# A fused attention and mixture-of-experts kernel: schedule constants, the root of the layer norm, and eight more split down products

## The chip, the cores and the metric

The kernel runs on all 8 cores of one Trainium2 chip. Each core takes 4 of the 32 sequences; nothing is exchanged between cores. The metric is device time in microseconds (us) of the slowest core. Each core has a matrix engine (TensorE, PE in the profile), VectorE (DVE), ScalarE (ACT), GpSimd (POOL) and queues that issue transfers (SP's is the one used in the main loop).

## What is computed

Cut to what matters, per sequence of 256 tokens with 128 features:

```python
xn = (x - mean) / sqrt(var + 1e-5)
q, k, v = rope(xn @ Wq.T + bq), rope(xn @ Wk.T + bk), xn @ Wv.T + bv   # 16 heads of 8
attention = softmax(q k^T / sqrt(8)) v, then @ Wo.T + bo
# experts: the first half of the sequences' tokens per core is tile 0, the rest tile 1
scores = sigmoid(xn @ router.T)                  # 32 experts in 4 groups of 8
groups: sum of the two best of each, the best two groups stay; of them the best four experts
weights = 2.5 * scores of the four / their sum
y = sum_e weight_e * ((silu(xn @ gate_e) * (xn @ up_e)) @ down_e) + shared expert
out = x + attention + y
```

All experts are computed for all tokens and weighed, with a weight of zero where not chosen.

## The kernel before, in words

Every instruction is placed by hand; each engine runs its own list in order and waits on semaphores. A core's 1,024 tokens are two tiles of 512. The front part normalises x (8 blocks of 128 tokens, shared between ScalarE and VectorE by `OWN`), turns the blocks on TensorE (`turn_x`), splits the result into a rounded part and a rest (so that three fast products give the accuracy of a slow fp32 one), projects k, q, v and the router's logits of tile 0, and routes tile 0. Warm-up products (`warm`) on zeros fill TensorE's waits.

The main loop runs over steps `s` from -2. In it lie 32 attention half-groups `p = s` (scores for the maxima, `maxima` on VectorE, which are then turned by `turn_max` and sent by SP's `put_max`), and, `BACK` = 5 steps later, the scores again with exponentials on ScalarE and products with V (`values`, every other step). Between them lie 34 expert units `m`: 17 kinds (16 pairs of experts and the shared one, kind 0) for each tile. A unit is `gate` (three products into GB), `tanh` on ScalarE, `gated` on VectorE, `up` (three products into UB), `times_up` on VectorE, then for pairs `weighted` on GpSimd and `down` on TensorE into YB. `UNIT_SKIPS` lists steps without a unit. Steps below are numbered by `s`; unit, weigh, part and down steps follow from the lists at the head of `program`.

A `down` product is one fp32 product of two instructions, except for units from `PARTED[0]` to `PARTED[1]`: there ScalarE rounds the hidden values (`round_hidden`), GpSimd makes the rest (`rest_hidden`), and three fast instructions replace the two slow ones. Their down weights are rounded and split at the steps of `PART_DOWN` (`round_down`, `rest_down`) into the halves of K4 and Q4 that the first half of attention has left.

Expert weights are split three steps ahead of their unit (`split_expert`, ScalarE then GpSimd). Routing of tile 1 runs on VectorE between loop steps, at the steps of `ROUTE_LATE`: `open_route`, `first_eight`, `group_mask`, `first_four`, then `weigh_chosen` on GpSimd and `share_out`. Each routing operation waits on the last through the semaphore `routed`. The weights go out to memory (`keep_weights`, SP) and come back broadcast (`spread`, SP, 512 KB for two units).

The rotated q and k of tile 1 are spilled and loaded back by SP in the stacked layout (`spill_out`, `load_stack`, one transfer per head row of each of K4 and Q4; the steps are `SPILL` and `LOAD`). Attention at step 16 (`PSTEPS // 2`) waits for all eight loads (`stack_in`). SP's list within a step is: `put_max`, `keep_weights`, `spread`, `spill_out` and `load_stack`, `store`.

GpSimd's order within a step is `split_expert`, rope and rests of tile 1, `weighted`, `rest_hidden`, `rest_down`.

Of the kernel before, what the change touches and what calls it, by code (L numbers as in the profile page):

```python
# [14 lines left out]
P = 128  # L15
# [54 lines left out]
PARTED = 19, 31  # L70
PARTED_SLOTS = 3
PART_LAG = 2
PART_DOWN = {21: (3, 3), 22: (4, 7), 23: (8, 11), 24: (12, 15)}
# [24 lines left out]
def program(nc, x, moe_w, attn_w, wo_w, biases, router_b, table, out):  # L98
# [17 lines left out]
    assert all(ORDER[m][0] and 3 <= ORDER[m][1] < KINDS - 1 for m in range(MU) if parted[m])  # L116
# [70 lines left out]
    with ExitStack() as stack:  # L187
# [51 lines left out]
        OTn = sb("OTn", [P, L])  # L239

# [45 lines left out]
        dve = sem("dve")  # L286
        var_done = sem("var_done")
# [61 lines left out]
        part_of = lambda X, a, b: X[:, a // 4, a % 4 * 128:(b % 4 + 1) * 128]  # L349
# [9 lines left out]
        OWN = (((0,), (1, 2, 3)), ((4, 5), (6, 7)))  # L359

# [3 lines left out]
        def _(sp):  # L364
# [68 lines left out]
            for s in STEPS:  # L433
# [16 lines left out]
                for n in range(2):  # L450
                    if s == SPILL[n]:
                        spill_out(n)
                    if LOAD[n] <= s < LOAD[n] + GH:
                        load_stack(n, s - LOAD[n])
# [7 lines left out]
        def _(pe):  # L462
# [200 lines left out]
            def down(m):  # L663
# [11 lines left out]
                if parted[m]:  # L675
                    pe.wait_ge(wd2_done, 1 + sorted(PART_DOWN).index(next(s for s in PART_DOWN if PART_DOWN[s][0] <= e <= PART_DOWN[s][1])))
                    pe.wait_ge(c2_done, part_rank[m] + 1)
                    product(YB[:, :], part_of(K4, e, e), part_of(Q4, e, e), c1[part_rank[m] % PARTED_SLOTS],
# [11 lines left out]
            turn_x(0)  # L690
            pe.wait_ge(wa1_done, 1)
# [35 lines left out]
        def _(act):  # L727
# [4 lines left out]
            def normalise(i):  # L732
                for a in OWN[i][0]:
                    last = act.activation(xn[:, a, :], x_all[:, a, :], ACT.Identity, scale=rstd[:, a:a + 1], bias=shift[:, a:a + 1])
                last.then_inc(xn_done[0], 1)
# [71 lines left out]
            def round_down(s):  # L807

                a, b = PART_DOWN[s]
                act.wait_ge(s_done, PSTEPS // 2)  # L810
                act.activation(part_of(K4, a, b), wd[:, a:b + 1, :].rearrange("p e c -> p (e c)"), ACT.Copy).then_inc(wd1_done, 1)
# [426 lines left out]
```

## Time and profile before

| | us |
|---|---|
| median of 3 runs | 168.76 (168.20 to 170.49) |
| the profiled execution | 169.86 |
| span of its slowest core (core 3) | 168.2 |
| spans of its other cores | 163.7 to 166.9 |

Busy time in the span of core 3: TensorE 148.0 us (88%), VectorE 114.5 (68%), GpSimd 92.1 (55%), ScalarE 90.3 (54%). A busy TensorE is not one at its peak, and a share over the whole span hides that the stages have different limits; the rows are therefore read stage by stage.

### The profile page before, as it was taken

What the parts mean: (1) busy time and instruction counts of PE and PEld (TensorE: products, weight loads), DVE (VectorE), ACT (ScalarE), POOL (GpSimd) and SP (SyncE); (2) the same over time, 40 slices, a digit from 0 to 9 for tenths busy, and PEclk for the clock granted to TensorE, in tenths of its full rate; (3) what the DMA queues carried; (4) which work ended last, traced back from release to release, by engine and by line L of the source; (5) the groups of instructions that cost most, each with busy time, mean ns of one, the idle gap of its engine ahead of it and who ended that gap; (6) DMA issues with size and microseconds to landing.
All of it is one profiled execution on the core that took longest, in us unless ns stands there. A gap on an engine that the chain in (4) does not pass through costs nothing.

```text
span 168.2 us, 3644 instructions; the slowest of 8 cores (163.7 to 168.2 us)
## 1 busy us (share of the span) xinstructions
PE 148.0 (88%) x967; PEld 91.0 (54%) x967; DVE 114.5 (68%) x270; ACT 90.3 (54%) x156; POOL 92.1 (55%) x97
## 2 busy tenths in 40 slices
PE   6867989799789987978599999998999999999991
PEld 5655857565434533443255555554667566676550
DVE  0372978877795789897555869696897966554312
ACT  3055689366743442745634455649575566755520
POOL 2104544566999963406431353467997768867600
PEclk9969999999999999999969999999999999999998
DMA  3899500001994878543240035040521713000001
GB/s 104 208 257 329 216 4 10 0 1 29 245 286 100 217 182 310 145 133 86 69 125 2 28 98 124 7 125 1 129 74 55 189 46 86 5 0 0 0 4 62
DMA packets 7879, 17.20 MB, mean 102 GB/s; under 512 B 2020, under 2 KB 2788, under 8 KB 7732
## 3 DMA queue, kind: packets, MB, share of 16 engines
q1 hardware_dynamic: 7428, 16.41, 35.3%
q10 hardware_dynamic: 432, 0.56, 1.2%
q8 instruction: 9, 0.15, 0.4%
q14 instruction: 10, 0.08, 0.2%
HBM read 14.63 MB, written 2.23 MB: 100 GB/s over the span
## 4 chain that ended last, share of the span: by engine, by line
PE 49%; DVE 19%; DMA 9%; issue 9%; SPq 7%; ACT 3%; POOL 1%; DVEq 1%; ACTq 0%; POOLq 0%
PE MB L609 7%; PE YB L681 6%; DVE MX L1084 6%; PE MSB L589 4%; SPq L391 4%; PE UB L470 4%; DMA x_all<-x 3%; PE UB L472 3%; PE UB L471 3%; PE GB L470 3%; PE GB L472 3%; PE GB L471 3%; DMA Q<-NM 2%; PE MB L466 2%; DMA Q<-spill 2%
## 5 line engine op out<-in xcount | busy, mean ns | idle before, releaser
L939 POOL TENSOR_TENSOR chain<-chain,WB 128x512 f32<-128x512 f32 x32 | 40.9, 1285 | 17.3 <-DVE chain L1129 17.1
L1084 DVE TENSOR_REDUCE MX<-MSB 128x4 fp32r<-128x1024 f32 x32 | 39.0, 1220 | 3.4 <-PE MSB L589 3.4
L789 ACT ACTIVATE PT<-MSB 128x1024 f32<-128x1024 f32 x32 | 32.7, 1021 | 12.5 <-PE MSB L594 9.1
L1119 DVE SCALAR_TENSOR_TENSOR chain<-chain,GB 128x512 f32<-128x512 f32 x27 | 18.5, 686 | 21.1 <-ACT chain L805 20.9
L805 ACT ACTIVATE chain<-GB 128x512 f32<-128x512 f32 x27 | 16.1, 596 | 29.9 <-PE GB L472 29.9
L681 PE MATMUL YB<-chain,wd 128*128 128x512 f32 x42 | 22.1, 624 | 1.9 <-POOL chain L939 1.9
L589 PE MATMUL MSB<-K,Q 24*128 24x256 f32 x128 | 16.1, 324 | 7.4 <-DVE MX L1084 3.7
L589 PEld LDWEIGHTS MSB<-K,Q 24*128 24x128 f32 x128 | 9.9, 183 | 20.4 <-issue 20.4
L470 PE MATMUL GB<-xs,wm 128*128 128x512 f32 x34 | 18.4, 542 | 1.7 <-ACT chain L803 0.9
L1129 DVE SCALAR_TENSOR_TENSOR chain<-chain,UB 128x512 f32<-128x512 f32 x27 | 18.6, 688 | 2.0 <-PE UB L472 1.9
L898 POOL TENSOR_TENSOR wm<-stage,wm 128x256 fp32r<-128x256 f32 x12 | 8.9, 738 | 17.8 <-ACT wm L730 17.7
L470 PE MATMUL UB<-xs,wm 128*128 128x512 f32 x34 | 16.6, 489 | 0.6 <-DVE chain L1126 0.4
L609 PE MATMUL MB<-PT,V 128*9 128x256 f32 x256 | 16.8, 380 | 0.1
L594 PE MATMUL MSB<-Q,K 25*128 25x256 f32 x128 | 16.1, 328 | 0.0
L472 PE MATMUL UB<-xs,wm 128*128 128x512 f32 x34 | 13.7, 402 | 0.0
L471 PE MATMUL UB<-xs,wm 128*128 128x512 f32 x34 | 13.6, 400 | 0.0
L472 PE MATMUL GB<-xs,wm 128*128 128x512 f32 x34 | 13.5, 396 | 0.0
L466 PE MATMUL MB<-PT 128*128 128x256 f32 x26 | 10.2, 575 | 3.6 <-DVE var L1143 2.0
L471 PE MATMUL GB<-xs,wm 128*128 128x512 f32 x34 | 13.3, 393 | 0.0
L934 POOL TENSOR_TENSOR qk<-chain,qk 128x512 fp32r<-128x512 f32 x9 | 11.7, 1295 | 2.1 <-ACT qk L822 2.1
L681 PEld LDWEIGHTS YB<-chain,wd 128*128 128x128 f32 x42 | 7.6, 195 | 7.5 <-issue 6.4
L466 PEld LDWEIGHTS MB<-PT 128*128 128x128 f32 x26 | 7.7, 303 | 5.7 <-issue 4.0
(161 smaller groups left out, 259.6 us busy)
## 6 DMA issues: line engine op xcount, KB each, us to landing
WB<-wide SPq DMA_DIRECT2D x32, 256.0 KB, 4.3
stage<-moe_w SPq DMA_DIRECT2D x2, 768.0 KB, 13.7
spill<-qk SPq DMA_DIRECT2D x6, 256.0 KB, 4.0
wd<-moe_w SPq DMA_DIRECT2D x1, 1088.0 KB, 14.5
Q<-NM SPq DMA_DIRECT2D x64, 1.0 KB
K<-spill SPq DMA_DIRECT2D x4, 192.0 KB
Q<-spill SPq DMA_DIRECT2D x4, 192.0 KB
WB<-moe_w SPq DMA_DIRECT2D x1, 640.0 KB, 10.4
```

The costliest lines, as they stand in the source:

```text
L466: pe.matmul(MB[:, 0:L], still[:, 0:P], still, start=True, stop=True)
L470: pe.matmul(out, w1, x1, start=start, stop=False)
L471: pe.matmul(out, w2, x1, start=False, stop=False)
L472: return pe.matmul(out, w1, x2, start=False, stop=stop)
L589: most = pe.matmul(MSB[:, e, n * L:(n + 1) * L], Q4[r:r + ROWS, g, c + n * P:c + (n + 1) * P], K4[r:r + ROWS, g, c:c + L], start=True, sto ...
L609: last = pe.matmul(MB[QUAD * j:QUAD * j + HV, 0:L], V[:, b * QB + kb, GH * g + j, :], PT[:, u % 2, j // 2, c:c + L], start=(kb == 0), stop ...
L681: pe.matmul(YB[:, :], wd[:, e], chain[:, m % CHAIN, :], start=first_of, stop=last_of).then_inc(d_done, 1)
L789: act.activation(PT[:, u % 2, hp, :], MSB[:, 2:4, :].rearrange("p e c -> p (e c)"), ACT.Exp, scale=1.0 / float(np.sqrt(np.float32(HD)))).t ...
L939: pool.tensor_tensor(chain[:, m % CHAIN, :], chain[:, m % CHAIN, :], WB[:, wide_slot(m), routed_rank[m] % 2, :], ALU.mult).then_inc(c_done, 1)
L1084: v.tensor_reduce(place, MSB[:, 0:2, :].rearrange("p e (q c) -> p e q c", q=QB), AX.X, ALU.max, negate=True).then_inc(mx_used, 1)
L1119: v.scalar_tensor_tensor(ch, ch, 1.0, GB[:, :], ALU.add, ALU.mult).then_inc(a_done, 1)
L1129: v.scalar_tensor_tensor(ch, ch, 0.5, UB[:, :], ALU.mult, ALU.mult).then_inc(b_done, 1)
```

## The change

- Root. VectorE's chain from the statistics to the reciprocal root is reordered (the difference of the halves' means is taken first, with its own semaphore `diff_done`; halving the mean moves behind the variance) and the correction after ScalarE's root `s` of `v` is 0.5/s + s * 1/(2v), whose 1/(2v) does not need the root. Four dependent operations after the root become three, one of which does not wait.
- Turning. `xn_done` counts single blocks; `turn_x` turns each block when it is there, in the order of `TURN_ORDER`. `WARM_SHIFT` falls from 2 to 0, and one warm-up product stands behind the turns of tile 0.
- Routing of tile 1 in six pieces: `compare_groups` (part of the old `group_mask`) at step 7, `group_mask` and `first_four` at step 8, `find_fourth` (the part of the old `first_four` with the index) at step 9; before, `group_mask` ran at 8 and `first_four` at 9.
- GpSimd puts `weighted` ahead of `split_expert` from step 9 on.
- `UNIT_SKIPS` loses step 15: units 13 to 33 run one step earlier. The turn of attention output 0 at step 15 thereby moves from GB to MB, at the end of the step.
- `LOAD`: the second set loads at steps 11, 12, 12, 13 instead of 11 to 14.
- `PARTED` is units 12 to 32 (21, before 19 to 31, 13). Down weights of kinds 12 to 16 are split at steps 12 and 14 into new buffers `down1` and `down2`, kinds 1 to 11 at steps 21, 22 and 23 into K4 and Q4.

```diff
-SPILL, LOAD = (5, 8), (7, 11)
+SPILL, LOAD = (5, 8), ((7, 8, 9, 10), (11, 12, 12, 13))
-UNIT_SKIPS = (7, 9, 11, 13, 15)
+UNIT_SKIPS = (7, 9, 11, 13)
+WEIGH_AHEAD = 9
-WARM_FIRST, WARM_VAR, WARM_SHIFT = 8, 3, 2
-ROUTE_LATE = {"open": 5, "eight": 6, "groups": 8, "four": 9, "chosen": 10, "share": 11}
+WARM_FIRST, WARM_VAR, WARM_SHIFT, WARM_TURNED = 8, 3, 0, 1
+ROUTE_LATE = {"open": 5, "eight": 6, "compare": 7, "mask": 8, "four": 8, "index": 9, "chosen": 10, "share": 11}
-PARTED = 19, 31
+PARTED = 12, 32
+OWN_DOWN = 12
-PART_DOWN = {21: (3, 3), 22: (4, 7), 23: (8, 11), 24: (12, 15)}
+PART_DOWN = {12: (12, 14), 14: (15, 16), 21: (1, 4), 22: (5, 8), 23: (9, 11)}
...
+        TURN_ORDER = ((1, 0, 2, 3), (4, 6, 7, 5))
...
             def turn_x(i):
-                wait(pe, xn_done[0], i + 1)
-                wait(pe, xn_done[1], i + 1)
-                for a in range(NA):
-                    last = pe.transpose(XB[i][:, a * P:(a + 1) * P], xn[:, i * NA + a, :], ident)
+                for t in TURN_ORDER[i]:
+                    n, a = next((n, OWN[i][n].index(t)) for n in range(2) if t in OWN[i][n])
+                    pe.wait_ge(xn_done[n], i * len(OWN[0][n]) + a + 1)
+                    last = pe.transpose(XB[i][:, t % NA * P:(t % NA + 1) * P], xn[:, t, :], ident)
...
             turn_x(0)
+            warm(WARM_TURNED)
...
-            pool.wait_ge(xn_done[1], NT)
+            pool.wait_ge(xn_done[1], sum(len(own[1]) for own in OWN))
...
+                if s >= WEIGH_AHEAD:
+                    for m in weighed_at(s):
+                        weighted(m)
                 for e in split_at(s):
                     split_expert(e)
...
-            link(v.tensor_tensor(tmpa[:, :], stats[:, :, 1], stats[:, :, 4], ALU.subtract))
-            v.tensor_scalar(mean[:, :], mean[:, :], 0.5, None, ALU.mult)
+            v.wait_ge(diff_done, 1)
             link(v.scalar_tensor_tensor(tmpa[:, :], tmpa[:, :], 0.25, tmpa[:, :], ALU.mult, ALU.mult))
             v.scalar_tensor_tensor(var[:, :], var[:, :], 1.0 / D, tmpa[:, :], ALU.mult, ALU.add).then_inc(var_done, 1)
+            v.tensor_scalar(mean[:, :], mean[:, :], 0.5, None, ALU.mult)
             v.wait_ge(var_done, 1)
-            link(v.tensor_scalar(tmpa[:, :], var[:, :], EPS, None, ALU.add))
+            link(v.tensor_scalar(tmpa[:, :], var[:, :], EPS, 2.0, ALU.add, ALU.mult))
+            link(v.reciprocal(tmpa[:, :], tmpa[:, :]))
             v.wait_ge(std_done, 1)
-            link(v.reciprocal(rstd[:, :], tmpb[:, :]))
-            link(v.scalar_tensor_tensor(tmpb[:, :], rstd[:, :], -0.5, rstd[:, :], ALU.mult, ALU.mult))
-            link(v.tensor_tensor(tmpb[:, :], tmpb[:, :], tmpa[:, :], ALU.mult))
-            link(v.scalar_tensor_tensor(rstd[:, :], tmpb[:, :], 1.5, rstd[:, :], ALU.add, ALU.mult))
+            v.reciprocal(rstd[:, :], tmpb[:, :])
+            link(v.tensor_tensor(tmpa[:, :], tmpb[:, :], tmpa[:, :], ALU.mult))
+            link(v.scalar_tensor_tensor(rstd[:, :], rstd[:, :], 0.5, tmpa[:, :], ALU.mult, ALU.add))
```

## Rows read from the trace of the kernel before

**Rows 1.** The page: TensorE's busy tenths in 40 slices of the span

```profile
PE   6867989799789987978599999998999999999991
```

**Rows 2.** Waits of TensorE on core 3: us in total, times, longest

```profile
PE MSB L589 <- DVE MX L1084: 3.7, 5, 1.3
PE YB L681 <- POOL chain L939: 1.9, 3, 0.7
```

**Rows 3.** Timeline, TensorE: start, length, engine, line, tiles, [idle before it, releaser]

```profile
71.78 1.10 PE L681 MATMUL YB<-chain,wd 128*128 128x512 f32 x2 [0.67 <-POOL chain L939]
78.44 1.10 PE L681 MATMUL YB<-chain,wd 128*128 128x512 f32 x2 [0.67 <-POOL chain L939]
84.37 0.35 PE L589 MATMUL MSB<-K,Q 24*128 24x256 f32 x1 [2.11 <-DMA Q<-spill]
```

**Rows 4.** Timeline of VectorE, front part

```profile
10.08 0.20 DVE L1147 RECIPROCAL rstd<-tmpb 128x8 f32<-128x8 f32 x1 [0.22 <-ACT tmpb L837]
...
11.20 0.17 DVE L1151 SCALAR_TENSOR_TENSOR shift<-mean,rstd 128x8 f32<-128x8 f32 x1
```

**Rows 5.** Chain that ended last, core 3: start us, length us, what; the warm-ups

```profile
9.73 4.08 PE MB L466 x10
```

**Rows 6.** Timeline of core 5 (span 166.9 us), front part

```profile
12.44 1.75 POOL L953 TENSOR_TENSOR wa<-wa_raw,wa 128x512 fp32r<-128x512 f32 x2 [3.92 <-DVE chain L990]
13.85 0.47 PE L511 MATMUL MSB<-xs,wa 128*128 128x512 f32 x1
14.32 0.47 PE L514 MATMUL MSB<-xs,wa 128*128 128x512 f32 x1
```

**Rows 7.** Timeline of VectorE, routing of tile 0, then steps 7 to 11

```profile
24.64 0.19 DVE L1030 TENSOR_TENSOR gs<-top 128x16 f32<-128x16 f32 x1
...
55.49 0.69 DVE L1119 SCALAR_TENSOR_TENSOR chain<-chain,GB 128x512 f32<-128x512 f32 x1 [2.59 <-ACT chain L805]
...
58.31 1.34 DVE L1030 TENSOR_TENSOR gs<-top 128x16 f32<-128x16 f32 x1
...
60.22 0.29 DVE L1038 TENSOR_TENSOR beats<-beats,tab 128x128 f32<-128x128 f32 x1
...
61.22 1.22 DVE L1084 TENSOR_REDUCE MX<-MSB 128x4 fp32r<-128x1024 f32 x1
...
63.73 0.08 DVE L1058 MATCH_VALUE_LOAD i<-t,sfc 128x8 f32 x1
...
65.65 1.22 DVE L1084 TENSOR_REDUCE MX<-MSB 128x4 fp32r<-128x1024 f32 x1
...
70.82 0.97 DVE L1076 SCALAR_TENSOR_TENSOR wgt<-wgt,wsum 128x128 f32<-128x128 f32 x1
```

**Rows 8.** Timeline of GpSimd: weighings of steps 7 and 8, and of step 11

```profile
54.64 4.97 POOL L939 TENSOR_TENSOR chain<-chain,WB 128x512 f32<-128x512 f32 x4
...
70.37 1.27 POOL L939 TENSOR_TENSOR chain<-chain,WB 128x512 f32<-128x512 f32 x1
```

**Rows 9.** Timeline of SP's queue: loads of steps 12, 13, and of 14

```profile
73.17 1.06 SPq L382 DMA_DIRECT2D Q<-spill  x2
...
80.17 0.57 SPq L382 DMA_DIRECT2D Q<-spill  x1
```

**Rows 10.** A window: length, busy PE, PEld, DVE, ACT, POOL, PEclk, DMA, GB/s

```profile
85.00:89.00 4.00, 4.00 (x10) 2.29 (x9) 2.25 (x4) 1.33 (x2) 2.00 (x2) 0.57 0.43 131
```

**Rows 11.** Chain that ended last: a whole fp32 down product

```profile
98.29 0.86 PE YB L681 x2
```

**Rows 12.** Timeline of TensorE: one split down product and what follows it

```profile
154.40 0.40 PE L470 MATMUL YB<-qk,K 128*128 128x512 f32 x1
...
155.09 0.39 PE L470 MATMUL GB<-xs,wm 128*128 128x512 f32 x1
```

**Rows 13.** Windows of 5 us, columns as in rows 10

```profile
100.00:105.00 5.00, 4.91 (x45) 2.85 (x42) 4.05 (x7) 3.42 (x5) 2.37 (x2) 1.00 0.42 102
115.00:120.00 5.00, 4.27 (x38) 2.33 (x37) 4.54 (x7) 4.36 (x8) 5.00 (x5) 1.00 0.28 70
```

More of the change, by code:

```diff
@@ L115, in program @@
     parted = [PARTED[0] <= m <= PARTED[1] for m in range(MU)]
-    assert all(ORDER[m][0] and 3 <= ORDER[m][1] < KINDS - 1 for m in range(MU) if parted[m])
+    assert all(any(a <= ORDER[m][1] <= b for a, b in PART_DOWN.values()) for m in range(MU) if parted[m])
+    assert OWN_DOWN - 1 <= GROUPS * NA
     part_rank = [sum(parted[:m]) for m in range(MU)]
@@ L348, in program, with part_of @@
         c2 = [qk2[:, 0, :], qk2[:, 1, :], wa[:, 1, 0:T]]
-        part_of = lambda X, a, b: X[:, a // 4, a % 4 * 128:(b % 4 + 1) * 128]
+        rounded, rests = (K4, down1), (Q4, down2)
+        def part_of(X, a, b):
+            if a >= OWN_DOWN:
+                return X[1][:, (a - OWN_DOWN) * 128:(b - OWN_DOWN + 1) * 128]
+            assert (a - 1) // 4 == (b - 1) // 4
+            return X[0][:, (a - 1) // 4, (a - 1) % 4 * 128:((b - 1) % 4 + 1) * 128]
         wide_slot = lambda m: (routed_rank[m] // 2) % WIDE_SLOTS
@@ L452, in _ @@
                         spill_out(n)
-                    if LOAD[n] <= s < LOAD[n] + GH:
-                        load_stack(n, s - LOAD[n])
+                    for h in range(GH):
+                        if LOAD[n][h] == s:
+                            load_stack(n, h)
                 for b in range(B):
@@ L677, in down @@
                     pe.wait_ge(c2_done, part_rank[m] + 1)
-                    product(YB[:, :], part_of(K4, e, e), part_of(Q4, e, e), c1[part_rank[m] % PARTED_SLOTS],
+                    product(YB[:, :], part_of(rounded, e, e), part_of(rests, e, e), c1[part_rank[m] % PARTED_SLOTS],
                             c2[part_rank[m] % PARTED_SLOTS], start=first_of, stop=last_of).then_inc(d_done, 1)
@@ L733, in normalise @@
                 for a in OWN[i][0]:
-                    last = act.activation(xn[:, a, :], x_all[:, a, :], ACT.Identity, scale=rstd[:, a:a + 1], bias=shift[:, a:a + 1])
-                last.then_inc(xn_done[0], 1)
+                    act.activation(xn[:, a, :], x_all[:, a, :], ACT.Identity, scale=rstd[:, a:a + 1], bias=shift[:, a:a + 1]).then_inc(xn_done[0], 1)
             def keep_x(i):
@@ L968, in _ @@
                         rest_qk(1, n)
-                for m in weighed_at(s):
-                    weighted(m)
+                if s < WEIGH_AHEAD:
+                    for m in weighed_at(s):
+                        weighted(m)
                 for m in part_at(s):
@@ L1035, in group_mask @@
                 v.tensor_tensor(beats[:, t, :, NG:2 * NG], sj, si, ALU.is_ge).then_inc(routed, 1)
+            def group_mask(i):
+                t = slice(i * NA, (i + 1) * NA)
+                n = i * ROUTING + 3
                 v.wait_ge(routed, n + 2)
@@ L1056, in first_four, with find_fourth @@
                 v.tensor_tensor(level[:, t, :], sfc[:, t, :], least, ALU.is_equal)
+            def find_fourth(i):
+                t = slice(i * NA, (i + 1) * NA)
+                n = i * ROUTING + 8
                 for a in range(i * NA, (i + 1) * NA):
@@ L1162, in _ @@
             first_eight(0)
+            compare_groups(0)
             group_mask(0)
@@ L1165, in _ @@
             first_four(0)
+            find_fourth(0)
             v.wait_ge(mx_zero, 1)
@@ L1188, in _ @@
                     first_eight(1)
-                if s == ROUTE_LATE["groups"]:
+                if s == ROUTE_LATE["compare"]:
+                    compare_groups(1)
+                if s == ROUTE_LATE["mask"]:
                     group_mask(1)
@@ L1192, in _ @@
                     first_four(1)
+                if s == ROUTE_LATE["index"]:
+                    find_fourth(1)
                 if s == 0:
```

18 lines of the change are left out of this document (12 added, 6 removed).

## The prediction

> **What bounds the kernel now.** I read the page first [rows 1]: TensorE is nine tenths busy or more in almost every slice from 88 us on, and visibly less before that, with its low slice at 80 to 84 us. So there are two regimes, and an edit is priced by the one it falls into. Then the waits of TensorE on core 3 [rows 2]: it waits 3.7 us for VectorE's maxima and 1.9 us for GpSimd's weighing; its timeline shows 2.1 us more, once, for the spilled q of tile 1 [rows 3]. In the timelines all but about 1 us of these lies between 62 and 85 us (steps 10 to 16). Last the chain that ended last: it runs through VectorE's statistics, the warm-up products, the turns, VectorE's rope and routing, SP's queue, and from 84 us through TensorE with little else. The reader is to see: up to 84 us VectorE and the transfers it triggers set the pace; after it TensorE's own work does.
>
> **Front: root and turning.** Dependent small VectorE operations are 0.27 to 0.31 us apart. The old order took tmpa third, the new one first: variance at 9.17 us instead of 9.41. Then: plus eps 9.45, its reciprocal 9.72, and with a step of 0.31 for a reciprocal (its 0.20 [rows 4] and the usual gap) 1/root at 10.03, product at 10.14, sum at 10.41, shift at 10.68 instead of 11.20 [rows 4]: 0.5 us. On core 3 that is not what TensorE waited for: ten warm-up instructions fill 9.73 to 13.81 at 0.41 each [rows 5], with the granted clock at 0.50. Six remain (to 11.95), the turns follow about 1.7 us earlier and, still at half clock, take up to 0.6 us more: about 1.2 us. On a core whose clock is up, such as core 5, the old turns waited for the last block; turned one by one they end 1.1 us earlier, but the second product of the projection then waits for GpSimd's rest of the weights (12.44, first of two operations about 1.3 us, and the product at 13.85 right behind it [rows 6]), which moves only the 0.5 us of the root. The product at 14.32 [rows 6] needs VectorE's rest too and can come at 13.56: 0.8 us. Bounds 0.5 and 1.6. The chain to the routing of tile 0, the weights and their broadcast is without slack from there, so I let it pass whole. The extra warm-up behind the turns lies in TensorE's wait for the 0.6 us of the rounding: nothing; without that cover it would cost 0.4.
>
> **Steps 8 to 13: routing and weighing.** At step 7 VectorE is idle for 2.6 us, so the 1.9 us from the group sums to the masks (58.31 to 60.22) are hidden there [rows 7]. But the first of those, 16 elements wide, took 1.34 us and ended as GpSimd's four weighings ended (54.64 plus 4.97 is 59.61 [rows 8]); at tile 0 the same line took 0.19 [rows 7]. Whatever comes first at that place will wait too, if it reads as this did. Choice: the masks' first operation inherits the wait. Then masks end at about 60.45, `first_four` without index adds 1.05, and the maxima of step 9 start at 61.5 instead of 61.22; the index block (63.73 to 65.05) is 1.32 and the maxima of step 10 start at 64.98 instead of 65.65 [rows 7]: 0.67 us. If the wait is not inherited, 1.7.
> Of that choice the Trainium skill says the same: SBUF — State Buffer, section on its two separate sides, has a VectorE instruction with two SBUF inputs and a GpSimd one that reads SBUF exclude each other for a whole instruction. By that rule the sum keeps 0.67 and not 1.7; the trace's 1.34 against 0.19 us agrees.
> At step 11 GpSimd's weighing (70.37 [rows 8]) lies under the last operation of `share_out`, 0.97 us [rows 7] where tile 0's took 0.29. With weighing first it runs under the maxima, which read PSUM: another 0.68. Third, TensorE waited twice 0.67 us (before 71.78 and 78.44 [rows 3]) for a weighing that stood behind a split, which itself waited for ScalarE. The first overlaps with what VectorE sets, the second is gained: 0.67. Together 2.0 us; the ends are 1.0, and 3.9 if all TensorE waits here go. The splits come up to 1.3 us later but are due three steps ahead. Of SP's queue, the broadcasts that waited for weighings can only come sooner.
>
> **Step 16: the stack load.** The last load is issued at 80.17 because at step 14 it stands behind four maxima transfers and two of the weights; the two before it went out at 73.17 [rows 9]. At step 13 it follows them by 0.6 us, at about 74.8, lands some 4 us later (from 80.17 it took until just before 84.37 [rows 3]) at 79, and is due at 82.3, less the 2.0 above, plus 1.4 for the unit now in step 15: 81.7. Nothing else of SP's is pushed past: `put_max` of step 14 comes 0.6 us later at worst, due five steps on. So the 2.1 us [rows 3] go. Next comes the clock. Behind that wait TensorE falls from 2.4 to 1.2 GHz: over 85 to 89 us the granted clock is 0.57 [rows 10], which is 4 x 0.43 = 1.7 us of work lost. On most other cores TensorE falls to the lower level there as well. I take it as regained: 1.7, ends 0 and 1.9.
> The Trainium skill, TensorE: Matmul & The Clock Gate, in its part on the HAM clock gate, has the clock halve after idleness and return after sustained work; by it the regained 1.7 holds if no other idle stretch takes the place of this one. In this trace the shorter gaps of 0.6 to 1.3 us at 62 to 80 us are followed by no drop.
>
> **The unit in step 15.** TensorE's work is the same, moved from a bound stretch into one with idle; that idle is already counted. VectorE gets 1.3 us more there, and ScalarE 0.6; both have room once the 2.3 us of index, lock and wait are gone. The turn of output 0 at the end of the step waits for ScalarE's copy, which lies under `up`: nothing.
>
> **Split down products.** A whole one takes 0.86 us [rows 11], a split one 155.09 minus 154.40 = 0.69 [rows 12]. Eight more of them save 8 x 0.17 = 1.3 us, all where TensorE is the bound. GpSimd gets 8 rests of the shape of a weighing (1.27 [rows 8]), 10.2 us, and about 1 us for three more kinds of weights; at 100 to 105 us it is busy 2.37 of 5 [rows 13], which is the cover. At steps 21 to 23 its load is 3.9, 3.9 and 3.6 us per step of 3.5: it falls 0.9 us behind, and down products come two steps behind their rests. At 115 to 120 it was full already (5.00 of 5, TensorE 4.27 [rows 13]), with waits of 0.7 us from ScalarE's rounding ahead of its tanh; those I leave as they are, one step earlier. ScalarE gets 8 x 0.6 us in the same place. Bounds: 0 and 1.4.
>
> **Tail.** With unit 33 a step earlier, TensorE has one split product and a turn less to do under the last exponential (0.4 us idle), and the last output's copy now lies between the last product and the copy of y (0.5 us); against it the last exponential no longer stands behind a tanh (0.5 us). I take a loss of 0.4, ends 0 and 1.
>
> **Sum.** Core 3: 1.2 + 2.0 + 2.1 + 1.7 + 1.3 - 0.4 = 7.9, span 168.2 to 160.3. Around the span lie 169.86 - 168.2 = 1.66 us, so the profiled execution would become 162.0. Core 5 gives 166.9 - (0.8 + 2.0 + 2.3 + 1.7 + 1.3 - 0.4 = 7.7) = 159.2, with 1.66 160.9. The median of the runs, 168.76, is 1.1 under the profiled one, as if core 3's slow front were missing in it, and less 7.7 gives 161.1. I say 161.0.
>
> **Rivals.**
> - The routing's wait is not inherited, or more of the waits go: 1.0 to 1.9 us more, 160.0. For it: the order at GpSimd shifts a little. Against it: the wait ended with GpSimd's last weighing [rows 7, 8]. 0.12.
> - The half-clock stretch appears elsewhere on the slowest core, since one of eight suffices: 161.0 + 1.7 = 162.7. For it: core 3 had one in its front where others with the same idle had none, and warm-ups are removed. Against it: the one long wait in the loop is gone. 0.18.
> - The load still comes late, as SP is blocked in `put_max` or the broadcasts fill the transfer engines: 2.1 and 1.7 stay, 164.8. Against it: 2.7 us of slack above. 0.07.
> - The other side: ScalarE's `round_hidden` stands ahead of the exponentials and waits for GpSimd's weighing; if GpSimd is late, the exponentials are, and TensorE's scores wait each step. One GpSimd pass is 1.3 us; over 21 steps half a pass each is 13.7, and 161.0 + 13.7 = 174.7. It erases the gain from 0.37 us a step and is slower by over 2% from 0.53. Against it: the same pattern ran in 13 steps with TensorE above 4.7 of 5. For it: steps 21 to 23 are fuller than before. In full 0.03; in a few steps (4 us, 165) 0.10.
> - As worked out: 0.50, its own range 159.2 to 162.5.
>
> **Chances and range.** Two per cent, 3.4 us, is about what a measurement of this kernel can tell from no change: 165.4. Faster: 0.50 + 0.12 + 0.18, 0.04 of the late load and 0.04 of the partial queueing, 0.88. Within 2%: 0.03 + 0.06 = 0.09. Slower 0.03. The range takes all upper ends at 158.5 and, below the gain, clock not regained with low routing and tail, 164.8.
>
> **What would show it.** No wait of TensorE for Q<-spill, and PEclk at 1.00 behind it; weighings ahead of splits and no wait of L681 for GpSimd at steps 12 and 14; a first mask operation of about 1.3 us at step 8; turns ending 0.8 to 1.7 us earlier; YB written by three instructions 21 times; GpSimd at 4 of 5 busy from step 18 on. Wrong would be: gaps at `values` or scores in steps 16 to 25, or half clock anywhere behind 20 us.

## The result and the profile after

| | before | after |
|---|---|---|
| median of the runs shown with the change, us | 168.48 | 163.32 (162.79 to 164.59) |
| ratio, 95% interval | | 0.967 [0.962, 0.973] |
| profiled execution, slowest core's span, us | 168.2 (core 3) | 161.2 (core 5) |
| the same with core 5 / core 2, us | 166.9 / 163.7 | 161.2 / 159.9 |

The kernel is 3.3% faster: 5.2 us, where 7.7 were forecast (161.0). The changed kernel ran twice more beside the experiments, with ratios of 0.972 [0.966, 0.977] and 0.979 [0.972, 0.986]. The medians differ by 5.1 to 5.3 us in all three; over the executions that the ratios are made of, which leave out those far above the lowest of their kernel, by 5.0, 5.0 and 4.1.

The page of the changed kernel, TensorE's busy tenths and the clock granted to it (40 slices of the span of core 5):

```profile
PE   5958989799789996989979999999999999999981
PEclk9999999999999999999999999999999999999999
```

The low slice at 80 to 84 us [rows 1] is gone, and no slice of this core is at half clock. TensorE's longest waits on core 5 (engine, line, what it waited for; us in total, times, longest):

```profile
PE MSB L604 <- DVE MX L1115: 3.4, 4, 1.6
PE GB L485 <- DVE chain L1150: 0.9, 2, 0.5
PE MB L646 <- ACT OTn L781: 0.7, 1, 0.7
PE YB L696 <- POOL chain L957: 0.6, 1, 0.6
```

Beside [rows 2] the maxima still cost 3.4 us, the waits for GpSimd's weighing fell from three to one, and there is none for the spilled q. Where they lie, in core 5's timeline of TensorE:

```profile
61.96 0.35 PE L604 MATMUL MSB<-K,Q 24*128 24x256 f32 x1 [1.60 <-DVE MX L1115]
...
71.53 0.35 PE L604 MATMUL MSB<-K,Q 24*128 24x256 f32 x1 [0.65 <-DVE MX L1115]
...
80.47 0.38 PE L604 MATMUL MSB<-K,Q 24*128 24x256 f32 x1
...
82.61 0.47 PE L485 MATMUL GB<-xs,wm 128*128 128x512 f32 x1 [0.50 <-DVE chain L1150]
...
83.93 0.35 PE L604 MATMUL MSB<-K,Q 24*128 24x256 f32 x1 [0.39 <-DVE MX L1115]
...
156.49 0.68 PE L646 MATMUL MB<-woT,OTn 128*128 128x128 f32 x4 [0.72 <-ACT OTn L781]
```

The scores of step 16 (80.47) start without a wait, where [rows 3] had 2.11 us; SP's queue shows why, with the last three loads of the second set issued together:

```profile
71.49 1.53 SPq L396 DMA_DIRECT2D Q<-spill  x3
73.88 2.41 SPq L405 DMA_DIRECT2D Q<-NM  x4
```

But the first row above, a wait of 1.60 us at the scores of step 10, is longer than any wait for maxima before: there it was 0.74 at this step and 1.25 at the next, and that of the next is gone. VectorE on core 5, steps 7 to 9, shows where it comes from (compare [rows 7]):

```profile
50.98 1.20 DVE L1051 TENSOR_TENSOR gs<-top 128x16 f32<-128x16 f32 x1
52.29 0.63 DVE L1055 TENSOR_TENSOR beats<-gs 128x64 f32<-128x64 f32 x1
52.84 1.31 DVE L1056 TENSOR_TENSOR beats<-gs 128x64 f32<-128x64 f32 x1
...
56.89 1.04 DVE L1064 TENSOR_TENSOR beats<-beats,tab 128x128 f32<-128x128 f32 x1
58.03 0.29 DVE L1066 TENSOR_REDUCE rank<-beats 128x16 f32<-128x128 f32 x1
58.42 0.97 DVE L1069 SCALAR_TENSOR_TENSOR sfc<-rank,sfc 128x128 f32<-128x128 f32 x1
...
60.08 0.29 DVE L1081 TENSOR_TENSOR above<-sfc,t 128x128 f32<-128x128 f32 x1
...
60.49 1.22 DVE L1115 TENSOR_REDUCE MX<-MSB 128x4 fp32r<-128x1024 f32 x1
```

and GpSimd at the same time:

```profile
52.80 4.97 POOL L957 TENSOR_TENSOR chain<-chain,WB 128x512 f32<-128x512 f32 x4
57.98 1.26 POOL L957 TENSOR_TENSOR chain<-chain,WB 128x512 f32<-128x512 f32 x1 [0.20 <-DMA WB<-wide]
59.21 0.78 POOL L916 TENSOR_TENSOR wm<-stage,wm 128x256 fp32r<-128x256 f32 x1
```

Each product of VectorE with two tiles of SBUF as inputs that falls under a weighing is long, and each ends just after a weighing does (the 0.63 ends just after the expert split that runs from 52.10 to 52.84). Before, one product of the chain (`gs`, 1.34) paid for that; now five do. The masks' first product (L1064, 1.04) is the wait that the prediction said it would inherit. The one in `sfc` (L1069, 0.97) is new: the weighing of step 9, which stands ahead of the split now, starts at 57.98.

On the seven other cores that weighing follows the row of four without a gap, the same product is shorter, and TensorE's wait at step 10 is 1.40 to 1.42 us. Core 2:

```profile
57.05 0.78 DVE L1069 SCALAR_TENSOR_TENSOR sfc<-rank,sfc 128x128 f32<-128x128 f32 x1
```

On core 5 the weighing started 0.20 later because it waited for its broadcast weights (the row above, `<-DMA WB<-wide`), and the product and TensorE's wait grew by the same 0.2. So the usual price of this clash is 0.78 less 0.29, about 0.5 us, and a late broadcast adds to it.

**Where the time went.** Spans of different cores mix the stages with their half-clock stretches. So I cut two cores' spans at the starts of VectorE's maxima and compare like with like: core 2, which had no half clock in either kernel, and core 5, which had it in the one before, behind the long wait. Windows of TensorE on core 2 (length, busy, operations, clock, DMA share, GB/s), first before, for steps 8 to 12, 15 to 17, and step 26 to the last exponential:

```profile
53.22:69.47 16.25, 13.55 (x95) 1.00 0.77 206
...
77.65:86.10 8.45, 6.34 (x62) 1.00 0.38 94
...
117.97:152.53 34.56, 34.02 (x251) 1.00 0.20 55
...
sum 156.76, PE 139.30; mean PE 17.41
```

then after:

```profile
53.31:68.38 15.07, 13.19 (x94) 1.00 0.78 205
...
76.85:83.52 6.67, 5.75 (x52) 1.00 0.13 32
...
115.59:149.05 33.46, 32.85 (x246) 1.00 0.21 57
...
sum 152.45, PE 137.65; mean PE 17.21
```

All eight stages, lengths in us from the first product of the variance, `var<-stats` (by then x has arrived), to the end:

| stage (starts of the maxima) | core 2 before | after | | core 5 before | after | |
|---|---|---|---|---|---|---|
| to step 0 | 20.07 | 19.25 | -0.82 | 20.10 | 19.26 | -0.84 |
| 0 to 8 | 26.21 | 26.61 | +0.40 | 26.24 | 26.61 | +0.37 |
| 8 to 12 | 16.25 | 15.07 | -1.18 | 16.23 | 15.27 | -0.96 |
| 12 to 15 | 8.18 | 8.47 | +0.29 | 8.17 | 8.48 | +0.31 |
| 15 to 17 | 8.45 | 6.67 | -1.78 | 10.29 | 6.66 | -3.63 |
| 17 to 26 | 31.87 | 32.07 | +0.20 | 31.84 | 32.04 | +0.20 |
| 26 to the last exponential | 34.56 | 33.46 | -1.10 | 34.71 | 33.46 | -1.25 |
| to the end | 11.17 | 10.85 | -0.32 | 11.08 | 10.61 | -0.47 |
| sum | 156.76 | 152.45 | -4.31 | 158.66 | 152.39 | -6.27 |

The changed kernel has one small product ahead of the mark that the first stage starts at; from the end of the statistics the front gained 0.72 (core 2) and 0.75 (core 5), and the sums are 0.1 too large by that. A core that had the half clock gained 6.3 us, one without it 4.3, and the median, which compares slowest cores, lies between. On core 2 TensorE's busy time fell by 139.30 - 137.65 = 1.65 (split products and warm-ups), its idle time by 2.66. The stages are not pure, since work moved between them: the unit of step 15 (1.4 us) came into steps 12 to 15 and left the part behind step 26, and steps 16 and 17 have no down product now.

### The profile page after: what moved, and what is told of

Its sections match the earlier page's. It is cut to its first block, busy times and chain, and to the rows that moved or that the text cites. A ratio compares the mean times of both kernels' runs of the same rounds, so it can differ in the third digit from the quotient of the medians.

```text
span 161.2 us, 3716 instructions; the slowest of 8 cores (159.9 to 161.2 us)
## 1 busy us (share of the span) xinstructions
PE 143.9 (89%) x973; PEld 90.6 (56%) x973; DVE 116.2 (72%) x270; ACT 94.7 (59%) x165; POOL 103.2 (64%) x106
## 4 chain that ended last, share of the span: by engine, by line
PE 54%; DVE 24%; issue 10%; ACT 4%; DMA 4%; POOL 2%; DVEq 1%; ACTq 0%; POOLq 0%
PE MB L624 8%; PE MSB L604 5%; PE UB L485 5%; DVE MX L1115 5%; PE GB L485 4%; DMA x_all<-x 4%; PE GB L487 3%; PE UB L487 3%; PE GB L486 3%; PE UB L486 3%; PE YB L485 3%; PE YB L487 3%; PE YB L486 3%; PE MB L630 2%; PE MSB L609 2%
## 5 line engine op out<-in xcount | busy, mean ns | idle before, releaser
L952 POOL TENSOR_TENSOR qk<-chain,qk 128x512 fp32r<-128x512 f32 x14 | 18.1, 1290 | 2.4 <-ACT qk L840 2.3
L485 PE MATMUL GB<-xs,wm 128*128 128x512 f32 x34 | 15.9, 467 | 1.8 <-ACT chain L818 0.9
L485 PE MATMUL UB<-xs,wm 128*128 128x512 f32 x34 | 16.4, 482 | 0.6 <-DVE chain L1157 0.4
L696 PE MATMUL YB<-chain,wd 128*128 128x512 f32 x26 | 13.1, 606 | 0.6 <-POOL chain L957 0.6
L487 PE MATMUL GB<-xs,wm 128*128 128x512 f32 x34 | 13.5, 397 | 0.0
L487 PE MATMUL UB<-xs,wm 128*128 128x512 f32 x34 | 13.5, 396 | 0.0
L486 PE MATMUL GB<-xs,wm 128*128 128x512 f32 x34 | 13.4, 394 | 0.0
L486 PE MATMUL UB<-xs,wm 128*128 128x512 f32 x34 | 13.4, 393 | 0.0
L481 PE MATMUL MB<-PT 128*128 128x256 f32 x24 | 8.6, 522 | 3.2 <-DVE PT L1163 1.6
L609 PEld LDWEIGHTS MSB<-Q,K 25*128 25x128 f32 x128 | 9.6, 183 | 1.8 <-issue 1.8
L485 PEld LDWEIGHTS UB<-xs,wm 128*128 128x128 f32 x34 | 6.4, 188 | 6.6 <-issue 6.0
```

Of the source, the lines that this page charges most:

```text
L485: pe.matmul(out, w1, x1, start=start, stop=False)
L486: pe.matmul(out, w2, x1, start=False, stop=False)
L487: return pe.matmul(out, w1, x2, start=False, stop=stop)
L609: score = pe.matmul(MSB[:, 2 + e, n * L:(n + 1) * L], K4[r:r + ROWS + 1, gk, c + n * P:c + (n + 1) * P], Q4[r:r + ROWS + 1, gk, c:c + L], ...
L952: pool.tensor_tensor(c2[part_rank[m] % PARTED_SLOTS], chain[:, m % CHAIN, :], raw(c1[part_rank[m] % PARTED_SLOTS]), ALU.subtract).then_inc ...
```

## The experiments

Lengths by stage come from the profiled executions (cores named); the medians have an uncertainty of about half a per cent, 0.8 us. First the changed kernel itself, twice, as the yardstick. The first repeat ran on the same chip as the two runs on the load and the one on the weighing of step 9, the second on that of the held weighing and of step 15 without a unit. The other four runs had a third chip without a repeat of the changed kernel, and are compared with 162.75; the kernel before has the same median, 168.06, on that chip and on the first.

> The changed kernel again, unchanged, as the yardstick for the others on the same chip. Expected by my theory: a ratio to the kernel before of 0.967, about 163.0 us, and within 0.5 us the same step-by-step times of VectorE's maxima as in its first profile. If the 1.3 us gaps between cores are chance of one execution, another core will be the slowest and its granted clock in the first 16 us will show half clock.

Measured: ratio 0.972 [0.966, 0.977], median 162.75 beside 168.06. All eight cores waited 1.40 to 1.42 us at the scores of step 10 and none fell to half clock there. The sum of stages on core 2 is 152.47 (152.45 in the first profile), so a stage behind step 0 agrees within 0.1. The part up to step 0 doesn't: in the two profiles it takes 19.24 to 20.1 us on cores at full clock, the longer ones on cores where x came early.

> The changed kernel again as the yardstick for the two others on the same chip. Expected: a ratio to the kernel before of 0.967 to 0.972, waits of 1.40 us for the maxima at the scores of step 10 on most cores, and half clock behind that wait on no core or one.

Measured: 0.979 [0.972, 0.986], median 163.26 beside 168.32; waits of 1.38 to 1.41 at step 10 on all cores, no half clock there.

**The load alone**, in the kernel before (with the loop that reads the list; the third load moves too, from step 13 to 12):

```
-SPILL, LOAD = (5, 8), (7, 11)
+SPILL, LOAD = (5, 8), ((7, 8, 9, 10), (11, 12, 12, 13))
...
```

> The kernel before with one edit: the last load of the spilled q of tile 1 stands in step 13 and not in step 14. Theory (the wait of 2.1 us at the scores of step 16 and the half clock behind it are one cause): no wait for Q<-spill, PEclk 1.00 over 76 to 92 us on every core, and a gain of 2.1 + 1.7 = 3.8 us on a core that had both, 2.1 on one that had no fall of the clock: median 168.5 to about 165.0, ratio 0.979. Rival (the stretch is bound by VectorE, so only part of the wait comes back): TensorE waits for VectorE's maxima instead, gain under 2.5 us, ratio above 0.985. Rival (the half clock comes at another place): PEclk under 0.8 in a slice behind 20 us, gain 2.1.

Measured: 0.991 [0.987, 0.995], median 166.00. On core 5 everything behind step 17 came 3.1 us earlier, on core 2 1.25. The wait for the spilled q is gone and PEclk is 1.00 over 76 to 92 us on all cores: wait and half clock were one cause. But not all of the 2.1 comes back. On core 2 TensorE waits next for:

```profile
81.28 1.10 PE L682 MATMUL YB<-chain,wd 128*128 128x512 f32 x2 [0.67 <-POOL chain L940]
```

a third time 0.67 for a weighing behind a split, which the long wait had covered. Alone the load brings 1.25, and the clock 1.7 on a core like 5 (3.1 less 1.25, less the 0.2 by which that core's wait was the longer one). The 0.67 needs the other order at GpSimd. The slowest core here was core 3 (165.5 us, the others 162.2 to 164.0): at the scores of step 10 it waited 1.89 us, where the others waited 0.75, and ran at half clock behind that. So the cause of the theory held: no wait, no half clock. Its size didn't: the ratio is 0.991 and not 0.979, which is what the first rival gave, though the wait that came next was for GpSimd and not for VectorE. The second rival held on one core.

**The load at the old place**, in the changed kernel (the last two loads one step later, the rest of the change stays):

```
-((7, 8, 9, 10), (11, 12, 12, 13))
+((7, 8, 9, 10), (11, 12, 13, 14))
```

> The changed kernel with the last load of the spilled q put back into step 14 (the others stay). Theory: issued at about 77.8 us, landed four us later at 81.8 where attention of tile 1 wants it at 80.5: a wait of about 1.4 us, after it a fall of the granted clock on most cores that costs up to 1.7: 1.4 to 3.1 us slower than the changed kernel, and the gaps of 0.50 and 0.39 us for VectorE at step 17 are swallowed, so 1.0 to 3.1 in all. Rival (the short wait is too short for the clock to fall): 1.4 us at most and PEclk 1.00 behind it.

Measured: 0.977 [0.971, 0.983], median 163.68, 0.9 above the yardstick. The wait is there, 0.5 to 1.2 us by core; core 5:

```profile
80.75 0.35 PE L604 MATMUL MSB<-K,Q 24*128 24x256 f32 x1 [0.91 <-DMA Q<-spill]
```

No core fell to half clock behind it, and on core 5 the gaps of 0.50 and 0.39 at step 17 vanished in it, so that from the maxima of step 9 to those of step 18 only 0.2 us were lost (0 to 0.4 by core, from step 15 on). The rival with the short wait held. In this run on core 5 the load is issued 2.7 us before the scores of step 16 are due and lands 3.6 us later, where on core 3 of the kernel before it was 2.1 and 4.2; step 14 would nearly have done. The median's 0.9 is more than these stages show, and about its uncertainty; two cores of this profile also waited 1.81 and 1.87 at step 10 for a late broadcast, and one of them fell to half clock.

**The weighing of step 9 behind the split again:**

```
-WEIGH_AHEAD = 9
+WEIGH_AHEAD = 10
```

> The changed kernel with the weighing put ahead of the split from step 10 on and not from step 9 on. Theory (the gain of the routing pieces was eaten by the weighing of step 9, which now lies under the last product of the index block, 0.97 us where tile 0's took 0.29): that product takes 0.3 us, VectorE's maxima of step 10 and all that follow come 0.7 us earlier up to step 13, and the end 0.5 to 0.7 us earlier. Rival (TensorE's own work or GpSimd sets steps 9 to 11): the product is short but the maxima of step 11 come no earlier, 0.0 +- 0.2. Rival (the split now ahead makes down(9) late): TensorE waits 0.6 us or more for the weighing of step 9 and nothing is gained or 0.3 lost.

Measured: 0.981 [0.976, 0.986], median 164.56: 1.8 slower than the yardstick, the opposite of my theory. VectorE on core 5:

```profile
56.71 0.29 DVE L1069 SCALAR_TENSOR_TENSOR sfc<-rank,sfc 128x128 f32<-128x128 f32 x1
...
57.68 1.40 DVE L1081 TENSOR_TENSOR above<-sfc,t 128x128 f32<-128x128 f32 x1
```

`sfc` is short as expected, but the weighing now starts at 57.67, under `above`, which takes 1.40. The clash did not go, it moved to a product that it meets in full. The Trainium skill, SBUF — State Buffer, section on its two separate sides, has whoever comes first hold the shared ports for the whole instruction; the row agrees, as `above` began 0.01 us behind the weighing. TensorE's timeline shows what that costs:

```profile
60.67 0.35 PE L604 MATMUL MSB<-K,Q 24*128 24x256 f32 x1 [2.03 <-DVE MX L1115]
...
62.58 3.04 PE L696 MATMUL YB<-chain,wd 128*128 128x512 f32 x4
```

The wait of step 10 grew from 1.6 to 2.03 (from 1.40 on most cores), and behind it the two down products take 3.04 where they take 1.88 in the changed kernel: half clock, on five of eight cores. 0.4 us of VectorE at step 9 became 1.7 behind step 10 on core 5, or 0.6 and 1.9 against the cores that waited 1.40.

**The routing cut as before, GpSimd's order as after:**

```
-"compare": 7, "mask": 8, "four": 8, "index": 9
+"compare": 8, "mask": 8, "four": 9, "index": 9
```

> The changed kernel with the routing of tile 1 cut as before: the comparisons and masks both in step 8 and not 7 and 8, and the first four and the index both in step 9. Theory (the pieces save VectorE 0.67 us in the chain of steps 8 to 10, and the weighing of step 9 took it away again): the maxima of step 9 start about 0.3 us earlier than in the changed kernel, those of step 10 0.6 to 0.8 us later, and so all behind them. Rival A (the pieces save nothing, the chain is set by TensorE or GpSimd): the maxima of step 10 within 0.2 us. Rival B (the wait of TensorE for the maxima grows past the 2.03 us behind which five cores fell to half clock when the weighing of step 9 stood behind the split): 1.3 us more, 2 us slower in all.

Measured: 0.980 [0.976, 0.985], median 164.24. On core 2, which kept its clock, the maxima of step 9 came 0.6 us later than on core 2 of the changed kernel and not earlier, those of step 10 1.6 later, and so all behind them (counted from step 0). VectorE there, in step 8:

```profile
56.04 1.34 DVE L1051 TENSOR_TENSOR gs<-top 128x16 f32<-128x16 f32 x1
57.49 1.15 DVE L1055 TENSOR_TENSOR beats<-gs 128x64 f32<-128x64 f32 x1
58.57 0.77 DVE L1056 TENSOR_TENSOR beats<-gs 128x64 f32<-128x64 f32 x1
59.44 0.29 DVE L1064 TENSOR_TENSOR beats<-beats,tab 128x128 f32<-128x128 f32 x1
```

With five weighings in a row at GpSimd (52.38 to 58.56) the comparisons paid what the masks and `sfc` pay after. TensorE waited 2.0 us or more on seven cores, and three of them fell to half clock; that cost 0.3 us here, as TensorE waits 1.29 us for VectorE again at step 11 and the slow work lies in front of that wait. So the two edits can't be added. From the maxima of step 6 to those of step 10, in us:

| | split first in step 9 | weighing first in step 9 |
|---|---|---|
| routing as before | 17.21 (the kernel before) | 18.70 (this run, core 2; 17.90 to 18.83 by core) |
| routing in six pieces | 17.75 (the run above) | 17.11 to 17.31 (the changed kernel) |

Each edit alone costs 0.5 or 1.5 us; together they cost nothing, and gain nothing.

**The weighing held back**, the experiment that this suggests: GpSimd is idle for 3.6 us behind step 9 anyway.

```
+                if s == WEIGH_AHEAD:
+                    pool.wait_ge(level_done, NT)
                 if s >= WEIGH_AHEAD:
...
-  v.tensor_tensor(level[:, t, :], sfc[:, t, :], least, ALU.is_equal)
+  v.tensor_tensor(level[:, t, :], sfc[:, t, :], least, ALU.is_equal).then_inc(level_done, 1)
```

> The changed kernel with one wait added: GpSimd's first weighing ahead of a split, that of step 9, also waits until VectorE has written `level` (the last product of first_four of tile 1). Theory (the weighing of step 9 under the masks costs VectorE 0.49 to 0.68 us, GpSimd is idle for 3.6 us behind it anyway, and the wait of TensorE for the maxima at step 10, 1.40 us on most cores and 1.8 or more on some, is what makes single cores fall to half clock): the products `sfc`, `above` and `level` all take 0.29 us, the maxima of step 9 and 10 start 0.5 us earlier, TensorE's wait at the scores of step 10 is 0.9 us on all cores, none falls to half clock there, and the median is 0.5 to 0.8 us below the changed kernel's. Rival (the weighing is then late for the down product of step 10): a wait of 0.7 us for GpSimd at step 10 takes its place, difference 0.2 us at most. Rival (find_fourth takes the clash instead, as its operations then run under the weighing and the split): they grow by 0.5 us or more and the maxima of step 10 gain nothing.

Measured: 0.972 [0.966, 0.978], median 162.58 beside 163.26 for the changed kernel in the same comparison (ratio 0.979). Core 6:

```profile
58.07 0.29 DVE L1072 SCALAR_TENSOR_TENSOR sfc<-rank,sfc 128x128 f32<-128x128 f32 x1
...
59.04 0.29 DVE L1084 TENSOR_TENSOR above<-sfc,t 128x128 f32<-128x128 f32 x1
...
59.45 1.22 DVE L1118 TENSOR_REDUCE MX<-MSB 128x4 fp32r<-128x1024 f32 x1
```

```profile
59.80 1.27 POOL L958 TENSOR_TENSOR chain<-chain,WB 128x512 f32<-128x512 f32 x1 [2.38 <-DVE level L1085]
```

The weighing now runs under the maxima, which read PSUM, and they stay at 1.22. Step 6 to step 10 takes 16.65, 0.5 less than in the yardstick; TensorE's wait at step 10 is 0.80 to 0.93 on all eight cores, and none fell there. The down products of step 10 wait for nothing. The theory held in each row; that this version is faster than the changed kernel is shown by the stages, while the medians' 0.7 us alone would be within their uncertainty. That it keeps cores from half clock in general is not shown: in each of its six timed executions one to three cores have a mean granted clock of 0.99 or less (0.971 to 0.984 on the lowest), as core 7 has in this profile from half clock in its front (0.984).

**Weighing first in steps 9 and 10 only:**

```
-                if s >= WEIGH_AHEAD:
+                if s in (9, 10):
...
-                if s < WEIGH_AHEAD:
+                if s not in (9, 10):
```

> The changed kernel with the weighing ahead of the split in steps 9 and 10 alone, and behind it from step 11 on, as before. Theory: the last product of share_out takes 0.97 us again where it takes 0.29, and TensorE waits 0.67 us two or three times for a weighing at the down products of steps 12 to 16: 0.7 us from the first, 0.7 to 1.4 from the others, of which 0.3 are swallowed by the 0.9 us that TensorE waits for VectorE at step 17: 1.1 to 1.8 us slower, a ratio of 0.977 to 0.982 to the kernel before. Rival (only one of the waits is on the path, as in the sum made before): 0.7 to 1.0. Rival (both are swallowed by the waits for the maxima at step 12 and 17): under 0.4.

Measured: 0.986 [0.981, 0.990], median 165.53, 2.3 to 2.8 above the yardsticks and more than any theory said. The rows expected are there, core 5:

```profile
68.91 0.97 DVE L1107 SCALAR_TENSOR_TENSOR wgt<-wgt,wsum 128x128 f32<-128x128 f32 x1
```

```profile
69.88 1.10 PE L696 MATMUL YB<-chain,wd 128*128 128x512 f32 x2 [0.67 <-POOL chain L957]
...
76.55 1.10 PE L696 MATMUL YB<-chain,wd 128*128 128x512 f32 x2 [0.68 <-POOL chain L957]
...
85.82 0.35 PE L604 MATMUL MSB<-K,Q 24*128 24x256 f32 x1 [0.94 <-ACT PT L804]
```

Beside the maxima of step 9 the later ones slip by 0.7 at step 12, 1.6 at step 15, 2.0 at step 17 and 2.1 from there on. Neither was swallowed; that the unit in step 15 has taken the slack that covered one of them would explain it, but no run takes both out. The weighings ahead of the splits of steps 11 and on are the largest gain among the edits that were taken out one at a time: 2.1 us.

**Thirteen split products as before:**

```
-PARTED = 12, 32
-OWN_DOWN = 12
-PART_DOWN = {12: (12, 14), 14: (15, 16), 21: (1, 4), 22: (5, 8), 23: (9, 11)}
+PARTED = 19, 31
+OWN_DOWN = 16
+PART_DOWN = {21: (3, 4), 22: (5, 8), 23: (9, 12), 24: (13, 15)}
```

> The changed kernel with 13 split down products as before in place of 21. Theory: each whole one takes 0.86 us where a split one takes 0.69, eight of them 1.3 us; they lie where TensorE is the bound, so the end comes 1.3 us later. Rival (the added load of GpSimd and ScalarE made waits of its own of 0.4 us here and there, which go with it): 0.6 to 0.9 us later. Rival (the splits are hidden behind something else): no difference within 0.3 us.

(The down weights are split at steps 21 to 24, two of the four groups a kind larger or smaller than in the kernel before.) Measured: 0.974 [0.970, 0.978], median 163.50, 0.75 above the yardstick. Cores 0 and 3, whose clock held, sum to 153.34 and 153.39, 0.9 above 152.47. But they also waited 1.51 and 1.76 us at step 10, where the yardstick's cores waited 1.40, which has nothing to do with the splits. Cores 4 and 6, with 1.42 and 1.40 there, take 133.7 us from step 0 to the end, 0.6 above the yardstick's cores at full clock (133.0 to 133.2), with 1.2 more busy time of TensorE and 0.5 to 0.6 less idle time. That is the first rival: the splits save nearly the 1.3 us of work and pay almost half of it back in waits. The idle time also lies elsewhere. Steps 15 to 17 on core 3:

```profile
78.43:85.12 6.69, 6.66 (x55) 1.00 0.10 28
```

TensorE is busy 6.66 us where the changed kernel's is 5.75: the stage has the same length, with a down product in each step. A split product comes two steps behind a whole one, so the first of them leaves two steps without any: 16 and 17 now, 23 and 24 before and here. That hole costs 0.9 us of TensorE's time at 16 and 17; at 23 and 24 it cost about 0.7 (0.25 and 0.41 on this core, 111 to 112.5 us).

**Step 15 without a unit again:**

```
-UNIT_SKIPS = (7, 9, 11, 13)
+UNIT_SKIPS = (7, 9, 11, 13, 15)
```

> The changed kernel with step 15 again without a unit, as before. Theory (the unit's work is TensorE's in any place; in step 15 it fills idle time of TensorE only if there is some): all units from step 15 on come one step later, the two steps without a down product are 17 and 18, and the end is within 0.4 us, later by 0 to 0.4. Rival (the unit in step 15 shortened the path, as the tail of the old order has one more unit to do behind the last exponentials): 0.7 to 1.4 us later. Rival (step 15 has room for nothing, and the unit there pushes attention back): 0.3 us or more earlier.

Measured: 0.982 [0.976, 0.988], median 164.34, 1.1 above its yardstick; sum of stages 153.25 (core 5) and 153.53 (core 1), against 152.4 to 153.0. TensorE on core 5:

```profile
76.82 0.41 PE L637 MATMUL GB<-tab,ON 128*128 128x128 f32 x2 [0.92 <-DVE ON L1130]
...
157.91 0.63 PE L652 MATMUL GB<-tab,yt 128*128 128x128 f32 x4 [0.54 <-ACT yt L847]
```

Idle time in steps 12 to 15 is 1.56 instead of 0.65 us: the unit fills 0.9, with work that would otherwise stand ahead of the last exponentials (there this run is 0.95 longer). The rival with the shorter path held.

**The old warm-ups:**

```
-WARM_FIRST, WARM_VAR, WARM_SHIFT, WARM_TURNED = 8, 3, 0, 1
+WARM_FIRST, WARM_VAR, WARM_SHIFT, WARM_TURNED = 8, 3, 2, 0
```

> The changed kernel with the warm-up products of before: the two behind the shift are back and the one behind the turns is gone. Theory: on a core at full clock nothing in the front is hidden by them, they cost TensorE 0.2 to 0.6 us before the turns; on a core at half clock they cost 0.4 each. Median 0.3 to 0.8 us slower. Rival (they keep the clock up on the cores that fall): no slice of the first 20 us under 0.9 on any core, and the slowest core is as fast as with the changed kernel or 0.5 us faster.

Measured: 0.973 [0.967, 0.979], median 163.46, 0.7 above the yardstick, which the medians can't tell from nothing. The stage up to step 0 is 19.48 or 19.49 on cores 2, 4 and 5, the shortest of this run, where it is 19.24 to 19.26 on the shortest cores of each of the changed kernel's three profiles, with 0.35 us less busy time of TensorE: on a core at full clock the old warm-ups cost 0.24 us, the low end of the theory. The two slowest cores of the profiled execution (3 and 7) waited 2.21 and 2.11 us at step 10 and fell to half clock there. No core was at half clock in its first 20 us; of the 80 profiled cores of the changed kernel and its other variants, seven were. Whether the warm-ups matter to that stays open.

## Why the prediction was right, and where not

**Front (0.8 on a core like 5).** Right: 0.82 and 0.84 us up to the maxima of step 0 by the table's mark, 0.72 and 0.75 from the end of the statistics, kept up to step 7. The second product of the projection waits for GpSimd's rest of the weights, as said.

**Routing of steps 7 to 10 (0.67).** Wrong, by the whole term. The step that failed is "The 1.9 us from the group sums to the masks ... are hidden there", together with pricing the pieces against a GpSimd whose order I moved in the same breath. Inherited by the masks' first product, as chosen: 1.04, yes. But `gs` and the comparisons under the weighings and a split took 1.20, 0.63 and 1.31, more than the 2.6 us that VectorE had idle, so step 8 came 0.4 later; and the weighing of step 9 lay under `sfc`, 0.5 more on most cores and 0.68 on core 5. The maxima of step 9 came 0.9 us later and not 0.3. From there to those of step 10 the index block moved as forecast, 3.44 us (3.48 in the prediction, 4.43 before), which only made up for it. Step 6 to step 10: 17.2 before and 17.1 to 17.3 after. I had written that weighing first would move a clash away at step 11, and did not ask what it moves under at step 9.

**`share_out` (0.68) and the down waits (0.67).** Right in kind: 0.29 in place of 0.97, no wait of L696 at steps 12 and 14. Core 5:

```profile
69.15 0.29 DVE L1107 SCALAR_TENSOR_TENSOR wgt<-wgt,wsum 128x128 f32<-128x128 f32 x1
```

The size was too small, 1.35 against the 2.1 of the run without it. The load alone shows a third wait of this kind at step 16 that was not in the sum.

**Load (2.1 to 2.3) and clock (1.7).** The cause was right, and so was the clock: the two cores differ by 6.27 - 4.31 = 2.0, and by 1.9 in the run with the load alone, 0.2 of it the longer wait. The wait's size was not: 1.25 us alone, as the next wait was 0.67 behind. In the change that 0.67 went too, but steps 16 and 17 lost their down products and TensorE waited 0.50 + 0.39 for VectorE instead. That is a term I had not: the hole that split products leave was in the rows, and I looked only at where it had been.

**Unit in step 15 ("nothing").** Wrong: 0.9 to 1.1. I took the idle time there as spent by the other terms. It was not: without the unit, 0.92 for `ON` takes the place of the down product's 0.67.

**Split products (1.3).** 0.6 on like cores, 0.75 by the median: 1.2 us less work, 0.5 to 0.6 more waiting, with the hole at 16 and 17 in it. **Tail (-0.4).** 0.30 and 0.72 us of waits for 0.45 before, so about right.

**The sum and the median.** On core 5 the terms add to 7.7 and 6.3 came; too much by 0.7 in the routing, 0.7 in the splits with their hole and 0.9 in the load's wait, too little by 0.8 for the weighings and 0.9 or more for the unit. Taken out one at a time the edits do not add up to the whole (the load's last place is worth 1.25 us in the kernel before and 0.2 in the changed one), so this list shows where the sum erred and is no second sum. The other 1.1 down to the median's 5.2 is that I subtracted core 5's gain from the slowest core, whatever core that is. Before, six of eight profiled cores fell behind the same long wait. After it, the profiles of the changed kernel show one core of 24 at half clock, in its front, and it was 0.1 us short of the slowest. But in the sixteen timed executions of the changed kernel, none to four cores each have a mean granted clock of 0.99 or less (cores without half clock have 0.993 and more in its profiles), and in eleven of them the slowest core is one of those. Only the profiled ones show where it fell. The rival with the half clock on the slowest core (162.7) describes what the median of 163.3 holds better than the likeliest case did. The rival with the unhidden load did not show, nor did that of ScalarE's queue: from 85 us to 145 TensorE is busy 4.67 us of 5 or more in every window (core 3). Of the waits that the prediction's first paragraph adds up, 1.7 us and not about 1 lie outside 62 to 85 us; no term rests on that.

## What to carry to other kernels

A reordering on one engine has a price at each instruction that it newly overlaps on another. List, for the moved instruction's new place, what runs beside it and which of those read the same memory, before booking the gain; two such edits must be priced together. Idle time of an engine that a wait covers is free room for work: an edit that fills it is worth what it removes elsewhere. And of a wait that is removed, only the part up to the next wait comes back.

## What the runs showed of the hardware

**Which waits cost the clock.** In 88 profiled cores of the changed kernel and its variants, the wait at the scores of step 10 was under 1.55 us on 61, and none ran at half clock behind it; 1.55 to 1.95 on nine, three fell; 2.0 to 2.4 on 18, ten fell. The same wait with the same work before it falls on one core and not on the next: in the run with the weighing behind the split, 2.03 to 2.16 us on all eight, five fell. Behind the long wait for the load in the kernel before, 1.91 to 2.32 us, six of eight fell. A fall cost 1.3 us in the run with the weighing behind the split (core 5, from the maxima of step 10 to those of step 11), 1.7 behind the long wait of before, and 0.3 where TensorE waited again right behind it (routing cut as before). The kernel's time is the slowest core's, so where TensorE is not about to wait anyway, a wait of 2 us costs nearly twice itself as soon as one of the eight falls. Holding one weighing back by 2.4 us brought all eight profiled cores below that range.

**Where the longer waits at step 10 come from.** With weighing first and the routing in six pieces, the weighing of step 9 follows the one before without a gap on most cores; `sfc` takes 0.78 there and the wait is about 1.40. On eight cores it waited 0.14 to 0.52 us for its broadcast weights: `sfc` grew to 0.91 to 1.29 us and TensorE's wait to 1.55 to 1.92, and two of them fell. On a ninth it waited 0.73 and met the two products behind `sfc` instead (0.61 and 0.81 in place of 0.29); the wait was 2.11, and the core fell. So when a transfer lands decides which products of VectorE a weighing covers, and for how long.

**A weighing stretches what it meets, not what it follows.** Products of 0.2 to 0.3 us on VectorE took 0.6 to 1.4 under a row of weighings of 1.25 us each, and several in turn: a chain of small dependent products beside a steady stream of large ones on GpSimd pays at nearly each. Maxima over PSUM (1.22) and `MAX8` (0.43 to 0.47) did not grow.
